# Adapter and mixture-of-experts kernel: how the adapters' B reaches SBUF, and the order of four pieces of TensorE's work

**Profiler page.** How to read it: one execution, slowest core, us unless ns; L and a number is a source line. 1 busy time by engine, 2 the same in 40 slices (tenths; PEclk the granted TensorE clock), 3 DMA queues, 4 the chain that set the end, 5 groups by cost and what they waited for, 6 DMA issues and landing times.

```text
span 288.6 us, 4958 instructions
## 1 busy us (share of the span) xinstructions
PE 267.6 (93%) x1326; PEld 218.0 (76%) x1326; DVE 131.3 (46%) x293; ACT 125.0 (43%) x236; POOL 113.6 (39%) x93
## 2 busy tenths in 40 slices
PE   8978599999985999999999999999999999999980
PEld 4448488888864778788888888888888888888870
DVE  3483433699974766655323232323333333333310
ACT  5363434465125577464333333343334333434331
POOL 0012123000080446646374545365465555552333
PEclk9997879999996999999999999999999999999998
DMA  6999998999998799555656556565476565565255
GB/s 231 417 361 145 286 404 307 328 422 361 333 376 290 246 403 264 104 117 88 131 93 128 90 110 116 125 99 121 79 141 103 112 112 114 91 128 74 37 75 73
DMA packets 18726, 55.08 MB, mean 191 GB/s; under 512 B 2512, under 2 KB 2528, under 8 KB 18352
## 3 DMA queue, kind: packets, MB, share of 16 engines
q0 software_dynamic: 8848, 21.06, 38.3%
q1 hardware_dynamic: 9856, 33.72, 33.7%
HBM read 39.83 MB, written 22.81 MB: 217 GB/s over the span
## 4 chain that ended last, share of the span: by engine, by line
PE 70%; DMA 12%; DVE 10%; ACT 2%; SPq 2%; issue 2%; POOLq 1%; POOL 0%; ACTq 0%
PE bank L992 18%; PE bank L1049 12%; PE bank L1051 12%; PE bank L1050 12%; PE bank L1033 6%; PE bank L872 4%; DMA b_st<-b_parts 4%; DMA yg<-y_rows,idx_g 3%; PE bank L1040 3%; DVE weights L586 3%; DMA b_raw<-in_b_rows 3%; DMA b_parts<-b_hl 2%; DVE q_val L735 1%; PE bank L859 1%; PE bank L903 1%
## 5 line engine op out<-in xcount | busy, mean ns | idle before, releaser
L838 POOL DMA_INDIRECT out<-scaled,idx_s x39 | 61.9, 1587 | 80.4 <-ACT scaled L539 42.7
L1049 PE MATMUL bank<-weights,yt_hi 128*128 x156 | 65.4, 419 | 0.0
L825 POOL DMA_INDIRECT yg<-y_rows,idx_g x39 | 43.6, 1118 | 52.9 <-issue 44.5
L1051 PE MATMUL bank<-weights,yt_hi 128*128 x156 | 61.6, 395 | 0.0
L1050 PE MATMUL bank<-weights,yt_lo 128*128 x156 | 61.5, 394 | 0.0
L992 PE MATMUL bank<-weights,it_hi 128*128 x160 | 55.0, 387 | 0.8 <-ACT scaled L539 0.8
L586 DVE TENSOR_TENSOR yt_lo<-bank,yt_hi 128x512 fp32r<-128x512 f32 x39 | 27.0, 692 | 57.4 <-ACT yt_hi L558 57.4
L558 ACT CAST yt_hi<-bank 128x512 fp32r<-128x512 f32 x39 | 22.9, 587 | 53.4 <-PE bank L1033 53.4
L553 ACT ACTIVATE inter<-bank 128x256 f32<-128x256 f32 x39 | 15.0, 385 | 53.3 <-PE bank L1051 53.3
L776 DVE TENSOR_TENSOR inter<-inter,bank 128x256 f32<-128x256 f32 x39 | 16.4, 420 | 47.6 <-ACT inter L553 47.6
L992 PEld LDWEIGHTS bank<-weights,it_hi 128*128 128x128 f32 x160 | 29.8, 188 | 7.0 <-issue 1.1
(11 more groups left out here) (145 smaller groups left out, 295.0 us busy)
## 6 DMA issues: line engine op xcount, KB each, us to landing
raw<-in_experts SPq DMA_DIRECT2D x24, 512.0 KB, 9.5
y_rows<-y_sb SPq DMA_DIRECT2D x16, 256.0 KB, 5.2
out<-in_x SPq DMA_DIRECT2D x8, 512.0 KB, 6.3
x_raw<-in_xT SPq DMA_DIRECT2D x7, 512.0 KB, 9.2
y_rows<-in_x SPq DMA_DIRECT2D x2, 1536.0 KB, 9.4
b_st<-b_parts SPq DMA_DIRECT2D x6, 256.0 KB, 8.8
wt_raw<-in_wT SPq DMA_DIRECT2D x4, 256.0 KB, 3.9
w_nat<-in_w SPq DMA_DIRECT2D x1, 1024.0 KB, 7.4
```

The lines of the kernel that those rows point to most:

```text
L825: pool.indirect_dma_start(yg[:, s], None, y_rows, bass.IndirectOffsetOnAxis(idx_g[:, t:t + 1], 0)).then_inc(yg_in[s], 16)
L838: pool.indirect_dma_start(out, bass.IndirectOffsetOnAxis(idx_s[:, t:t + 1], 0), scaled[:, s], None, compute_op=ALU.add).then_inc(added[s], 16)
L1049: mm(ps_h[par][:], yt_hi[:, par, k], hi(e_up, k), start=(k == 0), stop=False)
L1051: final = mm(ps_h[par][:], yt_hi[:, par, k], lo(e_up, k), start=False, stop=(k == KD - 1))
```

**Timings so far.**

| | before |
|---|---|
| time, median of 3 runs | 290.72 us (289.96 to 291.67) |
| profiled execution, time / span | 290.4 / 288.6 us |
| TensorE busy, share of the span | 267.6 us, 93% |
| VectorE / ScalarE / GpSimd busy | 131.3 / 125.0 / 113.6 us |
| granted clock, mean; 33 to 40 us; 100 to 200 us | 0.966; 0.53; 1.00 |
| GB/s at 24 to 29.6; 33 to 40 us | 144; 466 |
| one base product in the chain at full clock (12 matmuls) | 2.74 us |
| ScalarE starts on a_raw; first products start; last logits end | 13.48; 23.32; 51.7 us |
| rank and count products start | 55.02 us |
| delta products of batches 4 and 5 start | 63.92 and 69.87 us |
| list product, start and duration | 73.11 us, 3.04 us |
| transposes of the first and the second gathered tile start | 86.76 and 90.49 us |

**Computes.**

```python
# x: (8, 256, 512); itok: (8,), the adapter of each batch; W: (512, 512)
# A: (8 adapters, 16, 512); Bm: (8 adapters, 512, 16); 8 experts, top 2, M = 256
def cond(x, W, A, Bm, scalings, itok):
    H = einsum('btd,od->bto', x, W)
    xa = einsum('btd,brd->btr', x, A[itok])
    delta = einsum('btr,bor->bto', xa, Bm[itok])
    return H + delta * scalings[itok][:, None, None]

def ffn(y, w_gate, wi_0, wi_1, wo):                 # y: 2048 tokens x 512
    top_logits, top_idx = top_k(y @ w_gate, 2)
    weights = softmax(top_logits)
    # tokens sorted by expert: out = (silu(y wi_0) * (y wi_1)) wo, weighted, summed per token
    ...

out = x + ffn(cond(x, ...), ...)
```

**Change tried.** B comes from the host as 96 rows (six copies of the 16 ranks) for all adapters, 4 KB a row and load, in four loads of two adapters each that stand in the queue behind x 2. They land in memory that expert 2's weights use later. For each of them ScalarE writes the high part of all 96 rows, and GpSimd overwrites the last 32 rows with the low part, between its gathers of A. The copy of B in DRAM, its two stores and six loads are gone. TensorE loads the adapters' registers one by one at the delta products rather than all eight at once, logits 6 and 7 stand ahead of a base product, the list product stands at batch 5 rather than 6, and the last tile's second half is made in another bank.

```diff
--- before.py
+++ after.py
@@ -88,9 +88,8 @@
     return c, late, np.zeros((2 * P, D), np.float32)
 
 
-def build(nc, xT, x, wT, w, a_all, b_rows, b_all, experts, consts, late_consts, zeros, out):
+def build(nc, xT, x, wT, w, a_all, bT, b_all, experts, consts, late_consts, zeros, out):
     y_rows = nc.dram_tensor("y_rows", (TOKENS, D), F32).ap()
-    b_parts = nc.dram_tensor("b_parts", (2, ADAPTERS, RANK, D), F32).ap()
 
     start = nc.sbuf_base + (-nc.sbuf_base) % 64
 
@@ -136,6 +135,7 @@
     q_eq = put("q_eq", [P, ENTRIES // 2, TILES, 2], BF16)
     r_eq = put("r_eq", [P, ENTRIES // 2, P, 2], BF16)
     assert top[0] <= start + 4 * one_expert
+    b_raw = put("b_raw", [AROWS, ADAPTERS, D], F32, start + 2 * one_expert)
     top[0] = start + 7 * one_expert
     wt_hi = put("wt_hi", [P, KD, D], F32R)
     wt_raw = put("wt_raw", [P, KD, D], F32, top[0])
@@ -220,8 +220,6 @@
     r_16 = put("r_16", [P, ENTRIES], BF16)
     expert_f = put("expert_f", [1, TILES], F32)
     wait_f = put("wait_f", [1, TILES], F32)
-    b_raw = put("b_raw", [P, D], F32)
-    b_hl = put("b_hl", [P, 2, D], F32R)
     assert top[0] <= nc.sbuf_usable_end, (top[0], nc.sbuf_usable_end)
     cmp_t = put("cmp_t", [1, TILES, EXPERTS - 1], F32, xl_at)
     cmp_n = put("cmp_n", [1, EARLY_TILES, EXPERTS * BLOCKS], F32, a_hl_at + 1536)
@@ -256,8 +254,7 @@
     wt_in = [S(f"wt_in{k}") for k in range(KD)]
     x_in = [None] + [S(f"x_in{b}") for b in range(1, BATCHES)]
     x0_in = [S("x0_in0"), S("x0_in1")]
-    b_rows_in, b_stored = S("b_rows_in"), S("b_stored")
-    b_in = S("b_in")
+    b_in = [S(f"b_in{i}") for i in range(ADAPTERS // 2)]
     pair_in = [[S(f"pair_in{e}_{i}") for i in range(PAIRS)] for e in range(EXPERTS)]
     y_stored = [S(f"y_stored{i}") for i in range(Y_SLOTS)]
     out_is_x, y_filled = S("out_is_x"), S("y_filled")
@@ -374,24 +371,14 @@
             load_wt(3)
             sp.dma_start(sconst[:], consts).then_inc(const_in, 16)
             sp.dma_start(w_nat[:], w).then_inc(w_nat_in, 16)
-            sp.dma_start(b_raw[:], b_rows).then_inc(b_rows_in, 16)
             sp.dma_start(b_nat[:], b_all).then_inc(b_nat_in, 16)
             sp.dma_start(a_raw[:], a_all).then_inc(a_in, 16)
             load_x(1)
             load_x(2)
-            load_x(3)
-            sp.wait_ge(b_lo_done, 1)
-            for part in range(2):
-                sp.dma_start(b_parts[part].rearrange("a r n -> (a r) n"), b_hl[:, part].bitcast(F32)).then_inc(b_stored, 16)
-            load_x(4)
-            load_x(5)
-            sp.wait_ge(b_stored, 32)
-            sp.wait_ge(g8_done, 1)
-            for part, rows in enumerate((slice(0, 2 * THIRD), slice(2 * THIRD, AROWS))):
-                for g in range(rows.start // RANK, rows.stop // RANK):
-                    sp.dma_start(b_st[g * RANK:(g + 1) * RANK].bitcast(F32), b_parts[part].rearrange("a r n -> r a n")).then_inc(b_in, 16)
-            load_x(6)
-            load_x(7)
+            for i in range(ADAPTERS // 2):
+                sp.dma_start(b_raw[:, 2 * i:2 * i + 2], bT[:, 2 * i:2 * i + 2]).then_inc(b_in[i], 16)
+            for b in range(3, BATCHES):
+                load_x(b)
             load_expert(0)
             store_y(0)
             store_y(1)
@@ -404,6 +391,7 @@
             store_y(4)
             store_y(5)
             start_out(0)
+            sp.wait_ge(b_lo_done, ADAPTERS // 2)
             load_expert(2)
             group_stored(0)
             store_y(6)
@@ -470,14 +458,16 @@
                     act.wait_ge(y_stored[tb % Y_SLOTS], 16 * (tb // Y_SLOTS))
                 nc.scalar.copy(y_sb[:, tb % Y_SLOTS], ps_y[tb % Y_RING][:]).then_inc(y_copied, 1)
 
+            def split_b(i):
+                act.wait_ge(b_in[i], 16)
+                nc.scalar.copy(b_st[:, 2 * i:2 * i + 2], b_raw[:, 2 * i:2 * i + 2]).then_inc(b_hi_done, 1)
+
             split_x0(0)
             split_wt(0)
             split_wt(1)
             split_x0(1)
             split_wt(2)
             split_wt(3)
-            act.wait_ge(b_rows_in, 16)
-            nc.scalar.copy(b_hl[:, 0], b_raw[:]).then_inc(b_hi_done, 1)
             act.wait_ge(a_in, 16)
             nc.scalar.copy(a_cat[:, :, :, 0, :], a_raw[:]).then_inc(a_hi_done, 1)
             split_x(1)
@@ -490,13 +480,17 @@
             for s in range(2):
                 final = nc.scalar.copy(a_hl[:, s, :, AROWS:AROWS + EXPERTS], ps_wg.rearrange("p (k e) -> p k e", k=KD))
             final.then_inc(w_gate_hi, 1)
+            split_b(0)
             split_x(3)
-            split_x(4)
+            split_b(1)
             act.wait_ge(scal_done, 1)
             scale_xa(0)
+            split_b(2)
             scale_xa(1)
+            split_b(3)
+            split_x(4)
+            scale_xa(2)
             split_x(5)
-            scale_xa(2)
             scale_xa(3)
             copy_y(0)
             copy_y(1)
@@ -534,7 +528,7 @@
 
                         nc.scalar.activation(scaled[:, par, 0:D // 2], ps_o[par][:, 0:D // 2], ACT.Copy, scale=w_tile[:, i])
                         act.wait_ge(t_down, t)
-                        nc.scalar.activation(scaled[:, par, D // 2:D], ps_o[1 - par][:, D // 2:D], ACT.Copy, scale=w_tile[:, i]).then_inc(t_scaled, 1)
+                        nc.scalar.activation(scaled[:, par, D // 2:D], ps_h[1 - par][:, D // 2:D], ACT.Copy, scale=w_tile[:, i]).then_inc(t_scaled, 1)
                     else:
                         nc.scalar.activation(scaled[:, par], ps_o[par][:], ACT.Copy, scale=w_tile[:, i]).then_inc(t_scaled, 1)
 
@@ -622,8 +616,6 @@
             split_x0(1)
             split_wt(2)
             split_wt(3)
-            dve.wait_ge(b_hi_done, 1)
-            low(b_hl[:, 1], b_raw[:], b_hl[:, 0]).then_inc(b_lo_done, 1)
             dve.wait_ge(a_hi_done, 1)
             low(a_cat[:, :, :, 1, :], a_raw[:], a_cat[:, :, :, 0, :]).then_inc(a_lo_done, 1)
             dve.wait_ge(const_in, 16)
@@ -803,9 +795,29 @@
                 picked_a = a_cat[:, :, bass.ds(a, 1)].rearrange("p k a c r -> p k a (c r)").to_broadcast(shape)
                 nc.gpsimd.tensor_copy(a_hl[:, b % 2, :, 0:AROWS].rearrange("p k (g c) -> p k g c", g=GROUPS), picked_a.bitcast(F32)).then_inc(a_ready, 1)
 
+            def split_b(i, copies):
+
+                pool.wait_ge(a_ready, copies)
+                if i > 0:
+                    pool.wait_ge(b_lo_done, i)
+                pool.wait_ge(b_hi_done, i + 1)
+                rows, two = slice(2 * THIRD, AROWS), slice(2 * i, 2 * i + 2)
+                nc.gpsimd.tensor_tensor(b_st[rows, two], b_raw[rows, two], b_st[rows, two].bitcast(F32), ALU.subtract).then_inc(b_lo_done, 1)
+
             pool.wait_ge(const_in, 16)
             pool.wait_ge(a_lo_done, 1)
-            for b in range(BATCHES):
+            gather_a(0)
+            gather_a(1)
+            split_b(0, 2)
+            split_b(1, 2)
+            pool.wait_ge(b_lo_done, 2)
+            gather_a(2)
+            split_b(2, 3)
+            pool.wait_ge(b_lo_done, 3)
+            gather_a(3)
+            split_b(3, 4)
+            pool.wait_ge(b_lo_done, 4)
+            for b in range(4, BATCHES):
                 gather_a(b)
             pool.dma_start(lconst[:], late_consts).then_inc(late_in, 16)
             for i in range(2):
@@ -887,10 +899,11 @@
             def adapter_of(b):
                 return pe.value_load(adapter_b[0:1, b:b + 1], min_val=0, max_val=ADAPTERS - 1)
 
-            def delta(b, a):
+            def delta(b, a=None):
+                a = adapter_of(b) if a is None else a
                 pe.wait_ge(xa_lo_done, b + 1)
                 if b == 0:
-                    pe.wait_ge(b_in, 16 * 2 * GROUPS)
+                    pe.wait_ge(b_lo_done, ADAPTERS // 2)
                 rows = b_st[:, bass.ds(a, 1)].rearrange("p a n -> p (a n)")
                 for j in range(2):
                     mm(ps_y[(2 * b + j) % Y_RING][:], xa_st[:, b, j * P:(j + 1) * P], rows, start=False, stop=True).then_inc(y_done, 1)
@@ -929,7 +942,6 @@
                 nc.tensor.transpose(ps_wg[:, c * EXPERTS:(c + 1) * EXPERTS], g8[:, c * P:(c + 1) * P], const(C_EYE, EXPERTS, EXPERTS))
             nc.tensor.transpose(ps_g, g8[:, D:], const(C_EYE, EXPERTS, EXPERTS)).then_inc(w_gate_done, 1)
             base(1, 0, (2, 3))
-            adapter = [adapter_of(b) for b in range(BATCHES)]
             pe.wait_ge(gate_copied, 1)
             for b in range(BATCHES):
                 final = mm(ps_gate[:, b * EXPERTS:(b + 1) * EXPERTS], select[:, b], g_all[:], start=True, stop=True)
@@ -942,39 +954,42 @@
             logits(0)
             first_product(3)
             logits(1)
-            delta(0, adapter[0])
+            delta(0)
             logits(2)
             first_product(4)
             base(1, 1)
             logits(3)
             first_product(5)
-            delta(1, adapter[1])
+            delta(1)
             logits(4)
             first_product(6)
             base(2, 0)
             logits(5)
             first_product(7)
```

(19 more changed lines are left out.)

**After the run.** The kernel now needs 1.1% more time.

The changed kernel takes 294.02 us (median of 4 runs, 293.52 to 294.76) against 290.69 us for the kernel before on the same chip: ratio 1.0114, 95% interval 1.0078 to 1.0151. It is slower by 3.3 us; I had forecast 3.5 us faster. Every ratio here leaves out executions that ran more than 1.5% above the fastest of their kernel.

What follows compares the result with a forecast made beforehand. The prediction took the kernel around the change as bound first by the path of the adapters' B, then by TensorE. It summed 3 + 0.5 = 3.5 us off 290.7, predicting 287.2 us, range 284.5 to 290.2.

Steps and rivals of the forecast that it cites:

- B no longer goes through DRAM: Path to the first delta product: B's DRAM trip and TensorE's 3.41 us idle go; delta and everything behind it 3 us earlier.
- The last subtraction ends at about 29.5 us: GpSimd before delta: four subtractions of 2 to 2.5 us between gathers; delta starts at 29.5 to 30, 3 us earlier.
- how the time could end on the other side: GpSimd's subtraction over 3 us beside VectorE: delta no earlier than 33, clock halved at the list, about 292.5 us; slower 0.08.
- The first products then wait for GpSimd instead of for the registers: TensorE before delta: register loads of 1.86 us mostly hide, but the first products wait for GpSimd; counted as nothing.
- Logits 6 and 7 ahead of a base product: Before the rank product: they go ahead of a 2.74 us base product, the rank product behind the same ones; nothing.
- The list product's idle time of 2 us: At batch 5: about paid by idle time before the first gathered tiles; expert 3's earlier load worth 0 to 1.5 us.
- the last tile's other bank: At the last tile, its second half made in another bank: gives at most 0.15 us.

**Why the prediction was wrong.**

I forecast 287.2 us, 3.5 us faster, by B reaching the delta product 3 us earlier; the kernel took 294.0 us, ratio 1.0114 to the kernel before.

**The main cause is the four subtractions of B's low part, put on GpSimd: with the list product in its old place they cost 3.5 us.** There the changed kernel stood at 1.0058 of the kernel before; with the subtractions cut from 1024 to 64 columns as well, at 0.9936. They turn a gain of 1.9 us into a loss of 1.7 us; the intervals leave 2 to 5 us for them. The traces show the same 3.5 us ahead of the first delta product: from ScalarE's start on x 3 it takes 12.39 us in the changed kernel and as much with the list product put back, and 8.87 and 8.88 us in the same two kernels with short subtractions. The second cause is the list product moved from batch 6 to batch 5: putting it back took the ratio from 1.0114 to 1.0058, and making that move alone in the kernel before cost 1.0061, 1.6 to 1.8 us either way.

Point by point:

- B no longer goes through DRAM, which takes a wait of 3.4 us off TensorE. Right: that wait is gone, and with the two costs out the kernel gained 1.9 us.
- The last subtraction ends at about 29.5 us, so the delta product starts 3 us earlier, I had said. This is the step that failed. The duration was right (2.34 to 2.43 us, estimated at 2 to 2.5), the schedule was not: the last one ended at 35.26, delta started at 35.50, and the rank product went from 55.02 to 57.42 us. GpSimd's queue started at 20.41, and its four subtractions (9.5 us), two gathers (1.2) and the gaps, of 0.73 us ahead of each gather, make 12.4 us: without any wait the last would have ended at 32.8, which gains next to nothing over the kernel before. My own durations, four of 2 to 2.5 us and two gathers of 0.77, already gave 30.0 to 32.0 from that start, and not 29.5. The other 2.5 us are the wait before the second subtraction: ScalarE's second copy of B stood behind x 3, which landed at 23.09, behind loads of B that ran at 254 to 291 GB/s and not at 400.
- That GpSimd and VectorE could get in each other's way had stood in my sentence on how the time could end on the other side, as a GpSimd subtraction of over 3 us. The outcome that I had named there (delta no earlier than 33 us, the list at half clock, a loss) came, but by another path: in the changed kernel GpSimd kept 2.4 us and the other engine stood. VectorE's subtraction of x took 2.96 us instead of 1.23 and ended 1.08 us after GpSimd's, a small one 2.59 instead of 0.41, and TensorE waited for neither. It was in the experiments that GpSimd paid too, 3.15 and 3.20 us for a subtraction that met one of VectorE's. So earlier loads or another order gained nothing: loading x 3 ahead of B moved delta by 1.3 us and left the ratio at 1.0136, and gathers first left delta at 35.73 us, ratio 1.0218. The Trainium skill says in GPSIMD Engine Reference, Key points, that GpSimd shares its SBUF interfaces with VectorE, with contention for VectorE instructions that have two SBUF inputs. The trace agrees: the slowed ones have both inputs in SBUF, while a copy of VectorE's from PSUM beside a GpSimd subtraction (25.34 us) took 0.20 us, as it did before (0.21).
- The first products then wait for GpSimd instead of for the registers, and I counted nothing for it. Wrong in size: the register loads had cost 1.86 us, the wait for the gather of batch 2 cost 5.68 us, and TensorE's granted clock stood at 0.50 (1.2 GHz) from 28.96 to about 41 us, after 5.68 us without work. The kernel before had been at that level twice, for about 3 us behind the register loads (from 23.3 us) and from 33 to 40. The wait comes from the same queue on GpSimd, so what it costs stands within the 3.5 us and not beside them.
- Logits 6 and 7 ahead of a base product were to bring nothing, since the rank product stands behind the same base products. The trace bears it out: the rank product starts right behind them, with no idle time. It was not run alone, nor were the single register loads or the last tile's other bank.
- The list product's idle time of 2 us was to be paid by the idle time before the first gathered tiles, with expert 3's load going out earlier. The idle time was 2.01 us and it was paid at tile 1 (35.1 us behind the rank product, before 35.5). But I had stopped there. The base products behind the list make the y blocks whose stores stand in the in-order DMA queue ahead of the weights. With the idle time the clock fell too (list product 4.58 us, not 3.04; with short subtractions the same wait left it at 3.05), the last y block came 6.1 us later (2.4 of it from the first stage), the queue moved 66 GB/s where it had moved 346, expert 3's load went out at 82.97 us instead of 76.18, later and not earlier, and tile 4's gather at 102.75 instead of 94.93.

What stays open: with the short subtractions and the list still at batch 5 the measured ratio is 1.0155 (1.0079 to 1.0231), no better than the change, where two additive costs would give about 1.000 (0.9936 plus 0.61%). The times of that run give 1.005, and its one trace shows the gain of 4 us before the rank product reaching the end; its executions spread over 4.8 us, and with a wait of 2.93 us for tile 4's gather the second stage may take back part of what the first gains. So the 3.5 us are shown at the end of the kernel only with the list at batch 6. VectorE's slowdown seems to have no part in them, since in the changed kernel's trace TensorE waits for none of the slowed subtractions; but cutting the columns removes both, and no run separates them. Nor was it run whether x 3 ahead of B pays once the subtractions are short.

**What to carry to other kernels.**

Before work moves to an idle engine, walk its queue and its neighbours' queues entry by entry: add up its durations and gaps from the first entry on (here 12.4 us, where I had about 9), look for a copy behind a load that now lands later, and where a two-input operation on GpSimd meets one on VectorE with both inputs in SBUF, count the two one after the other. When a piece of TensorE's work is moved earlier, look not only at whether TensorE has idle time to give but at what the displaced pieces feed: here stores in an in-order DMA queue, with the next weights and the last gather behind them. Two changes made together can hide that one half is worth having: the direct load with neither cost gave 1.9 us, though only with most of B's low part left out; where that part could be made more cheaply wasn't tried.

**What the runs showed of the hardware.**

- Subtractions of fp32 data with both inputs in SBUF, on VectorE and GpSimd at once, run nearly in turns. The one that starts second ends about its own duration after the other: VectorE's 128x1024 ended 1.08 us after GpSimd's (2.96 us in all, 1.22 alone), its 32x256 0.28 us after (2.59 in all, 0.41 alone), and GpSimd's 32x1024 took 3.15 to 3.20 us where VectorE's was under way, 2.36 otherwise.
- GpSimd's subtraction of 1024 columns takes 2.34 to 2.43 us on 32 partitions, with 64 columns 0.31 us: (2.36 - 0.31) / 960 = 2.1 ns a column. The Trainium skill, GPSIMD Engine Reference, section 3.1, gives 2.6 cycles an element, at its 1.2 GHz an estimate of 2.2 ns; the trace agrees.
- Four loads into 96 partitions with rows of 4 KB ran at 254 to 291 GB/s, and the loads into 128 partitions right behind them at 404 to 416 in the same queue. Both have rows of 4 KB; no run varied the number of partitions alone, and B's rows also lie 16 KB apart in DRAM where x's lie side by side.
